# The root of batch 14 moves from VectorE to GpSimd in a fused attention and expert kernel

### What is the reference?

```python
x = x + xattn(layernorm(x), ctx)          # 16 batches, 224 queries, 750 keys, 16 heads of 32
x_norm = y / max(norm(y), 1e-12)          # y = layernorm(x)
logits = x_norm @ c_norm.T + y @ w_route.T
gates = top_2_softmax(logits)             # two of eight experts
x = x + sum_e gates[e] * (gelu(y @ w1[e] + b1[e]) @ w2[e] + b2[e])
```

### What does the change do?

One constant changes, from 14 to 15:

```diff
 LN_STEPS, Y_STEPS, LATE_STEPS = 8, 16, 2 * RSQRT_STEPS + 3
-LATE = B - 2
+LATE = B - 1
```

### What does the profiler show before the change?

How to read it: one execution, slowest core, us unless ns; L and a number is a source line. 1 busy time by engine, 2 the same in 40 slices (tenths; PEclk the granted TensorE clock), 3 DMA queues, 4 the chain that set the end, 5 groups by cost and what they waited for, 6 DMA issues and landing times.

```text
span 1629.8 us, 33266 instructions
## 1 busy us (share of the span) xinstructions
PE 1507.0 (92%) x11422; PEld 1231.5 (76%) x11422; DVE 960.8 (59%) x1465; ACT 943.4 (58%) x2055; POOL 1066.8 (65%) x897
## 2 busy tenths in 40 slices
PE   4899999999999999999999999999999754999997
PEld 4777787878787877777777777777777443888896
DVE  6556556566666565656656565656564769444443
ACT  4466666666666666656666656665665360555554
POOL 3366867676767767767677676767776521566675
PEclk9999999999999999999999999999999775999999
DMA  6665666676767676766675757676756563687785
GB/s 195 104 90 101 125 109 126 112 136 112 131 111 131 111 132 111 143 106 131 109 136 98 143 100 144 101 141 99 141 90 122 129 237 21 117 142 138 133 142 89
DMA packets 113267, 199.29 MB, mean 122 GB/s; under 512 B 19873, under 2 KB 49153, under 8 KB 112977
## 3 DMA queue, kind: packets, MB, share of 16 engines
q1 hardware_dynamic: 98864, 165.81, 55.2%
q0 software_dynamic: 14240, 31.35, 10.8%
HBM read 64.29 MB, written 38.66 MB: 63 GB/s over the span
## 4 chain that ended last, share of the span: by engine, by line
PE 61%; POOL 19%; issue 8%; DVE 5%; ACT 4%; DMA 1%; POOLq 0%; SPq 0%; DVEq 0%; ACTq 0%
POOL psum_p L509 13%; PE M L342 8%; PE M L343 8%; PE M L344 8%; PE S L1581 8%; PE X L1558 7%; PE O L1597 6%; POOL ctx_l L493 3%; ACT pr L797 2%; POOL x_res L525 2%; PE X L1829 2%; PE X L1827 2%; PE X L1828 2%; PE M L1846 2%; PE M L1848 2%
## 5 line engine op out<-in xcount | busy, mean ns | idle before, releaser
L509 POOL TENSOR_TENSOR psum_p<-psum_p,pr 125x896 f32<-125x896 f32 x254 | 536.3, 2111 | 178.8 <-ACT pr L797 155.5
L1079 DVE TENSOR_REDUCE mx<-X 128x1 f32<-128x752 f32 x448 | 421.4, 941 | 365.6 <-PE X L1558 363.5
L797 ACT ACTIVATE pr<-S 125x448 f32<-125x448 f32 x768 | 394.6, 544 | 212.2 <-PE S L1581 199.0
L1581 PEld LDWEIGHTS S<-qst,kst 128*125 128x125 f32 x1536 | 235.3, 189 | 121.1 <-ACT pr L797 64.7
L1581 PE MATMUL S<-qst,kst 128*125 128x224 f32 x1536 | 287.1, 291 | 35.4 <-ACT pr L797 31.6
L1558 PE MATMUL X<-kh_s,q_own 128*128 128x376 f32 x896 | 241.8, 351 | 5.9 <-DVE mx L1079 5.9
L1597 PE MATMUL O<-pr,v 125*32 125x224 f32 x3072 | 188.5, 364 | 1.7 <-ACT pr L797 1.7
L506 POOL TENSOR_TENSOR psum_p<-pr 125x896 f32<-125x896 f32 x64 | 135.3, 2114 | 67.5 <-ACT pr L797 67.2
L1558 PEld LDWEIGHTS X<-kh_s,q_own 128*128 128x128 f32 x896 | 145.7, 190 | 43.9 <-issue 35.7
L670 POOL DMA_INDIRECT xg<-rows_d,table_x x63 | 64.2, 1020 | 101.5 <-DVE settled L1417 58.4
L493 POOL TENSOR_TENSOR ctx_l<-ctx_r,ctx_h 128x750 fp32r<-128x750 f32 x48 | 85.3, 1807 | 68.1 <-ACT ctx_h L712 68.1
(11 more groups left out here) (238 smaller groups left out, 2976.6 us busy)
## 6 DMA issues: line engine op xcount, KB each, us to landing
kst<-kh_s SPq DMA_DIRECT2D x128, 375.0 KB, 7.8
kst<-kl_s SPq DMA_DIRECT2D x64, 375.0 KB, 10.4
ctx_r<-ctxT SPq DMA_DIRECT2D x48, 375.0 KB, 12.2
qst<-qh_s SPq DMA_DIRECT2D x128, 112.0 KB, 2.8
rows_d<-x_res SPq DMA_DIRECT2D x32, 448.0 KB, 10.9
w_l<-w SPq DMA_DIRECT2D x16, 512.0 KB, 7.2
x_ln<-x SPq DMA_DIRECT2D x17, 448.0 KB, 11.1
qst<-ql_s SPq DMA_DIRECT2D x64, 112.0 KB, 3.0
```

The source lines that it names most:

```text
L509: pool.tensor_tensor(out=total, in0=total, in1=tiles[half], op=ALU.add).then_inc(sum_step, 1)
L797: act.activation(pr[0:KP, (3 * g + p) % 2, j, :, :], S[0:KP, n % SB, 0:2 * NQ].rearrange("p (i n) -> p i n", i=2), ACT.Exp).then_inc(exp_d ...
L1079: dve.tensor_reduce(mx[:, u:u + 1], X[:, :, 0:HALF[0][1]], AX.XY, ALU.max).then_inc(max_done, 1)
L1581: last = pe.matmul(S[0:KP, n % SB, NQ * h:NQ * (h + 1)], kst[:, i, j, o:o + KP], qst[:, i, j, :], start=True, stop=True)
```

### What were the times without the change?

| | us |
|---|---|
| median of three runs (lowest, highest) | 1636.24 (1633.12, 1640.2) |
| profiled execution, and its span | 1631.66, span 1629.8 |
| busy in the span: PE, DVE, ACT, POOL | 1507.0, 960.8, 943.4, 1066.8 |
| group 63: ACT's copy oT_h of group 62 (L815) starts | 1303.62 |
| group 63: fifth exponential (L797) starts | 1304.00 |
| group 63: last two sums of POOL (L509), start and length | 1306.43, 4.34 |
| group 63: third round of exponentials (L797) starts | 1310.71 |
| group 63: last denominators on PE (L1615) start | 1313.64 |

### What did the forecast say?

The prediction took a chain of small waits between engines to bound group 63; 4.6 us off the path, 4.3 net with a bias-copy delay of some tenths, gave 1636.24 - 4.3, about 1632 us, between 1628 and 1637.

### What happened to the run time?

About level: a run takes 0.21% less time than it did.

The changed kernel takes 1628.8 us (median of 20 runs, 1624.96 to 1633.34), the kernel before 1632.76 us in the same comparison (20 runs, 1629.57 to 1640.2). The medians lie 3.96 us apart; the ratio is estimated at 0.9979, with a 95% interval of 0.9969 to 0.9988, which is 3.4 us less, between 2.0 and 5.1. The profiled execution has a span of 1625.5 us, against 1629.8.

A forecast was written before the change was run, and what follows sets the result against it.

The forecast's parts named there:

- The forecast of 4.6 us for this step: Group 63: with the root's 13.02 us off VectorE, group 62's reciprocal starts at about 1297.0 instead of 1301.59, 4.6 us earlier.
- the 2.00 us operation: A small VectorE operation of 112x2, stretched during GpSimd's sums; cited as the sign for the strongest way to slower.
- its rival: GpSimd's root stretched by VectorE's work to 13 us, last denominators 1.8 us later, 1638 us; no chance of its own.
- the 5.40 us of an earlier batch: Root of batch 14 on GpSimd, after the sum at about 1295.9: takes 5.40 us, as an earlier batch shows.
- GpSimd has room for the root: Group 63's first sum begins at about 1301.3 instead of 1298.30; the last sums end near 1307.8, before the last denominators.
- some tenths: Expert bias copy behind GpSimd's constants, which gain only 3 us: may hold ScalarE's weight splitting up by some tenths.
- The step that failed: Behind the inversion: last denominators move from 1313.64 to about 1309.0; routing and experts follow and pass the gain on.
- The forecast of 4.3 us: Whole kernel: net gain counted after 4.6 us off the path and a possible bias-copy delay of some tenths.

### Why was the prediction right, and where a term of it was off?

The main cause of the gain is the wait that the change takes off the path: on VectorE the root of batch 14 stood ahead of the inversion of group 62 (the reciprocal of its softmax denominators, L1086) and held it, and ScalarE and TensorE behind it, 4.58 us longer than the denominators would have. Counted from the start of GpSimd's last four sums of group 62, the inversion moved from 14.52 to 9.94 us in both traces of the changed kernel. The forecast of 4.6 us for this step was right. With the root of batch 14 left out altogether the inversion stood at 9.95 us, and the kernel took 0.9981 of the time before, like the changed one with 0.9979.

The root was that long because of GpSimd: with four of GpSimd's sums cut short beside it, the same operations took 5.16 us instead of 13.02. The prediction had seen the 2.00 us operation, but used it only for its rival, in which GpSimd's root would be stretched the same way to 13 us and the kernel would end at 1638 us. That did not come: the root took 5.22 us on GpSimd, as the 5.40 us of an earlier batch had promised. Why it did not come is not tested. VectorE's work beside the root was mostly the inversion, whose tile lies in PSUM (where TensorE's results stand), and another inversion ran inside one of GpSimd's sums without waiting for it (last section). A trace of the rival in small may be the last operation of the root in that earlier batch: 0.37 us instead of 0.20, ending 0.05 us behind a VectorE operation on other tiles (1221.53 + 0.44 = 1221.97). The collision also decides where the root can go: with the root kept on VectorE but put behind the inversion, the inversion came as early (9.94 us), yet the root ran into the next sums, ScalarE stood idle for 5.04 us, and the ratio was 1.0007 (0.9993 to 1.0021).

That GpSimd has room for the root was right for the sums, and not quite for what stands behind them. The three sums of group 63 ended 20.59 us behind the start, ahead of the last denominators at 1308.81 - 1285.52 = 23.29. Behind them GpSimd clears a tile into which the expert bias is then copied. ScalarE's wait for that copy, which was put at some tenths, was 0.98 us in the second trace of the changed kernel; in the first there was none, as TensorE, at half its clock, held ScalarE up for longer.

The step that failed is that everything behind the inversion would move up unchanged, so that the last denominators would come 4.6 us earlier and 4.3 us would be left net. In the first trace the last denominators came 3.28 us earlier (23.29 instead of 1313.64 - 1287.07 = 26.57): 0.58 us were lost ahead of the last value products, in 32 others and four scores during which the clock rose later than before, and TensorE's granted clock was 0.50 in the stretch of the last value products and denominators, where it had been 1.00. These value products took 1.72 us instead of 0.96, and 2.50 us were left at ScalarE's copy oT_h behind the denominators. In the second trace the clock was full there, and 4.13 us were left at that copy, 3.13 at the routing behind the bias copy. So the two terms that were missing or too small are a half clock of TensorE that fell differently in the two executions (2.1 and 0.45 us) and the wait for the bias (none and 1.0 us). With idle time of TensorE filled by extra transposes in both kernels, and the value products at 0.96 us in both, the change was worth 51.87 - 47.83 = 4.04 us up to the routing.

The forecast of 4.3 us lies within the measured 3.4 us (2.0 to 5.1), and a second comparison of the same two kernels, 0.9988 (0.9973 to 1.0002), points to the lower part. That the two profiled spans differ by 4.3 us as well is chance, since 1.55 us of it lies ahead of the change. The forecast time of 1632 us was 3.2 us over the median of 1628.8, mainly because it was counted from a median of three runs, 1636.24, where 20 runs of the kernel before gave 1632.76; the median fell into the range of 1628 to 1637 by 0.8 us. What stays open is how often an execution has the half clock there; two traces of the changed kernel showed both cases.

### What carries over to other kernels?

Small operations on VectorE beside long GpSimd operations are not small: a chain of 27 that needs 5.2 us alone took 13.0, because four of them waited for about 2 us each, and the first for 0.4, until a sum of 2.1 us had ended. Put such a chain on the engine whose long operations it would wait for, in order with them, and look first at what stands behind it on the engine that it leaves. Where a change shifts a starved stretch by a few microseconds, compare distances from a common event in several traces before naming what became of the gain.

### What did the runs show of the hardware that was not expected?

When a VectorE operation of the root had waited out one of GpSimd's sums, the next one, of 0.16 us, still started in the pause ahead of the next sum, as at 1293.66 in the trace of before, where a sum ended at about 1293.61 and the next began at 1293.75; so beside back-to-back sums the root went on by two operations for each sum of 2.2 us. The inversion, which reads and writes a tile in PSUM, was not held by a sum. That of group 61, in the trace of before, begins 0.03 us behind the start of a sum and ends 0.5 us ahead of its end (VectorE, then GpSimd):

```profile
1280.21 1.55 DVE L1086 RECIPROCAL M<-M 128x224 f32<-128x224 f32 x1
```

```profile
1280.18 2.09 POOL L506 TENSOR_TENSOR psum_p<-pr 125x896 f32<-125x896 f32 x1 [1.50 <-ACT pr L797]
```

The clock granted to TensorE in the same stretch of the same kernel differed between two executions, 0.50 in one and 1.00 in the other, though the gaps ahead of it were equal: in both, 1.18 us of idle time stood ahead of the last scores and 0.52 us ahead of the last value products.
